# Two FFNs and the second layer's projections: fp32 operands in place of pairs of fp16 halves

## The diff under test

The two fp16 halves of each operand are gone: one fp32 tile (xf, xq, hid) takes the place of each pair, and each pair or triple of fp16 matmuls becomes one fp32 matmul. The weights of layer 1's projections are used as they were loaded. The ternary weights are written as fp32 over the raw ones. The splitting steps of ScalarE, VectorE and GpSimd are left out of the order; the order is otherwise the same.

```diff
-        def split_high(e, layer, g):
+        def move_normal(e, layer, g):
             e.wait_ge(xn_moved, ln_index(1, GTILES[g][-1]) + 1 if layer == 0 else ln_index(3, g) + 1)
-            act.copy(xhi[:, :, a:b], src).then_inc(hi2_done, 1)
-
-        def split_low(e, layer, g):
...
-            dve.tensor_tensor(xlo[:, :, a:b], src, xhi[:, :, a:b], ALU.subtract).then_inc(lo2_done, 1)
+            act.copy(xf[:, :, a:b], src).then_inc(xf_done, 1)
-        def split_hidden(e, layer, g, f):
...
-            engine.tensor_copy(hhi[0:size, f, a:b], h).then_inc(hhi_done, 1)
-            e.wait_ge(hhi_done, n + 1)
-            engine.tensor_tensor(hlo[0:size, f, a:b], h, hhi[0:size, f, a:b], ALU.subtract).then_inc(hlo_done, 1)
-        def weight_high(e, n):
...
-            act.copy(weight_halves(n)[0], RAW_W[n]).then_inc(wh_done, 1)
-        def weight_low(e, n):
...
-            pool.tensor_tensor(low, RAW_W[n], high, ALU.subtract).then_inc(wl_done, 1)
 # up0
                     for k in range(KC):
-                        for part, xs in enumerate((xhi, xlo)):
-                            last = MM(o[:, i, 0:b - a], w[:, k, f * P:f * P + size], xs[:, k, a:b],
-                                      start=(k == 0 and part == 0), stop=(k == KC - 1 and part == 1))
+                        last = MM(o[:, i, 0:b - a], w[:, k, f * P:f * P + size], xf[:, k, a:b], start=(k == 0), stop=(k == KC - 1))
 # down0
-                    e.wait_ge(hlo_done, up_index(0, g, f) + 1)
-                    for part, hs in enumerate((hhi, hlo)):
-                        last = MM(bank(DOWN_BANK[t])[0:ROWS[t], 0:DM], hs[0:size, f, COL0[t]:COL0[t] + ROWS[t]], t3[0:size, f, :],
-                                  start=(f == 0 and part == 0), stop=(f == NF0 - 1 and part == 1))
+                    e.wait_ge(hid_done, up_index(0, g, f) + 1)
+                    last = MM(bank(DOWN_BANK[t])[0:ROWS[t], 0:DM], hid[0:size, f, COL0[t]:COL0[t] + ROWS[t]], t3[0:size, f, :],
+                              start=(f == 0), stop=(f == NF0 - 1))
-            def halves_product(o, t, piece):
+            def full_product(o, t, w):
                 rows, cols = ROWS[t], slice(COL0[t], COL0[t] + ROWS[t])
-                e.wait_ge(wl_done, piece + 1)
-                high, low = weight_halves(piece)
-                terms = [(xs, k, w) for k in range(KC) for xs, w in ((xqhi, high), (xqhi, low), (xqlo, high))]
-                for i, (xs, k, w) in enumerate(terms):
-                    last = MM(o[0:rows, :], xs[:, k, cols], w[:, k, :], start=(i == 0), stop=(i == len(terms) - 1))
+                for k in range(KC):
+                    last = MM(o[0:rows, :], xq[:, k, cols], w[:, k, :], start=(k == 0), stop=(k == KC - 1))
 # up1 and down1: as up0 and down0, one fp32 matmul in place of two fp16 ones
 # ternary weights of the first FFN (GpSimd)
-                pool.tensor_scalar(q, raw, thr[0:rows, 0, i:i + 1], None, ALU.is_gt).then_inc(qstep, 1)
-                e.wait_ge(qstep, 3 * n + 1)
                 pool.tensor_scalar(less, raw, thr[0:rows, 1, i:i + 1], None, ALU.is_lt).then_inc(qstep, 1)
+                e.wait_ge(qstep, 3 * n + 1)
+                pool.tensor_scalar(raw, raw, thr[0:rows, 0, i:i + 1], None, ALU.is_gt).then_inc(qstep, 1)
                 e.wait_ge(qstep, 3 * n + 2)
-                pool.tensor_tensor(q, q, less, ALU.subtract).then_inc(qstep, 1)
+                pool.tensor_tensor(raw, raw, less, ALU.subtract).then_inc(qstep, 1)
```

More of the change, by code:

```diff
@@ L130, in build @@
         wo1_s = sb("wo1_s", [P, H1 * D1 // P, DM])
[L131 to L135, removed]
         b1c = sb("b1c", [P, NF1])
@@ L145, in build @@
         xn = sb("xn", [P, NT, DM])
-        xqhi = sb("xqhi", [P, KC, SO], F16)
-        xqlo = sb("xqlo", [P, KC, SO], F16)
-        halves0 = sb("halves0", [P, KC, 2, NR], F16)
+        xq = sb("xq", [P, KC, SO])
         stats = sb("stats", [P, NLN, 6])
@@ L152, in build @@
         mhalf = sb("mhalf", [P, 2])
-        xhi = sb("xhi", [P, KC, SO], F16)
-        xlo = sb("xlo", [P, KC, SO], F16)
+        xf = sb("xf", [P, KC, SO])
         KT1 = sb("KT1", [P, GP1, SO])
@@ L166, in build @@
         gate = cut(NFR * GN).rearrange("p (r n) -> p r n", r=NFR)
-        hhi = cut(8 * SO, F16).rearrange("p (f n) -> p f n", f=8)
         area1 = shared("area1", 7936)
@@ L197, in build @@
         cut = area3()
-        hid = cut(NFR * GN).rearrange("p (r n) -> p r n", r=NFR)
-        hlo = cut(8 * SO, F16).rearrange("p (f n) -> p f n", f=8)
+        hid = cut(NF1 * SO).rearrange("p (f n) -> p f n", f=NF1)
         on = sb("on", [P, KV0, SO])
@@ L204, in build @@
         less16 = sb("less16", [P, 2 * KC * F1 // U_PIECES], F16)
-        area2 = shared("area2", 2 * KC * F0 + NF0 * DM + 2 * KC * F1)
-        cut = area2()
[L209 to L213, removed]
+        raw1 = sb("raw1", [P, KC * F0])
+        raw2 = sb("raw2", [P, KC * F0])
+        raw3 = sb("raw3", [P, NF0 * DM])
+        raw4 = sb("raw4", [P, KC * F1])
+        raw5 = sb("raw5", [P, NF1 * DM])
+        t1, t2 = (r[:].rearrange("p (k f) -> p k f", k=KC) for r in (raw1, raw2))
+        t3 = raw3[:].rearrange("p (f d) -> p f d", d=DM)
+        u1 = raw4[:].rearrange("p (k f) -> p k f", k=KC)
+        u2 = raw5[:].rearrange("p (f d) -> p f d", d=DM)
+        area2 = shared("area2", 6 * NR + 2 * G1 * P)
+        cut = area2()
+        sizes = cut(KC * F1, F16)
         cut = area2()
@@ L282, in build @@
         xa_res = sem("xa_res")
-        hi2_done = sem("hi2_done")
-        lo2_done = sem("lo2_done")
+        xf_done = sem("xf_done")
         up_ready = sem("up_ready")
@@ L288, in build @@
         hid_done = sem("hid_done")
-        hhi_done = sem("hhi_done")
-        hlo_done = sem("hlo_done")
         down_ready = sem("down_ready")
@@ L294, in build @@
         xd_res = sem("xd_res")
-        wh_done = sem("wh_done")
-        wl_done = sem("wl_done")
-        xh_done = sem("xh_done")
         xo_moved = sem("xo_moved")
@@ L453, in split_high @@
             e.wait_ge(xn_moved, ln_index(1, GTILES[g][-1]) + 1 if layer == 0 else ln_index(3, g) + 1)
-            act.copy(xhi[:, :, a:b], src).then_inc(hi2_done, 1)
-        def split_low(e, layer, g):
-            a, b = columns(layer, g)
-            src = bank(TURN_BANK[g] if layer == 0 else 2)[:, 0:KC * (b - a)].rearrange("p (k s) -> p k s", k=KC)
-            e.wait_ge(hi2_done, 2 * layer + g + 1)
-            dve.tensor_tensor(xlo[:, :, a:b], src, xhi[:, :, a:b], ALU.subtract).then_inc(lo2_done, 1)
-        def split_hidden(e, layer, g, f):
[L464 to L472, removed]
-            engine.tensor_copy(hhi[0:size, f, a:b], h).then_inc(hhi_done, 1)
-            e.wait_ge(hhi_done, n + 1)
-            engine.tensor_tensor(hlo[0:size, f, a:b], h, hhi[0:size, f, a:b], ALU.subtract).then_inc(hlo_done, 1)
+            act.copy(xf[:, :, a:b], src).then_inc(xf_done, 1)
         UP1_BANKS = (0, 1, 3)
@@ L507, in build @@
         V_MOVES = [16 * len(value_moves(i)) for i in range(NT)]
[L511 to L524, removed]
-        def weight_high(e, n):
[L527 to L530, removed]
-            act.copy(weight_halves(n)[0], RAW_W[n]).then_inc(wh_done, 1)
-        def weight_low(e, n):
-            e.wait_ge(wh_done, n + 1)
-            high, low = weight_halves(n)
-            pool.tensor_tensor(low, RAW_W[n], high, ALU.subtract).then_inc(wl_done, 1)
         @block.sync
@@ L550, in _ @@
             loads(rawt_loaded,
-                  (raw1.rearrange("p (k f) -> p k f", k=KC), w1.rearrange("(k p) f -> p k f", p=P)),
-                  (raw2.rearrange("p (k f) -> p k f", k=KC), w2.rearrange("(k p) f -> p k f", p=P)),
-                  (raw3.rearrange("p (k f) -> p k f", f=DM)[:, 0:5, :], w3[0:640, :].rearrange("(k p) f -> p k f", p=P)),
+                  (t1, w1.rearrange("(k p) f -> p k f", p=P)),
+                  (t2, w2.rearrange("(k p) f -> p k f", p=P)),
+                  (t3[:, 0:5, :], w3[0:640, :].rearrange("(k p) f -> p k f", p=P)),
                   (raw3[0:64, 5 * DM:], w3[640:704, :]))
             loads(rawu_loaded,
-                  (raw4.rearrange("p (k f) -> p k f", k=KC), f1w1.rearrange("(k p) f -> p k f", p=P)),
-                  (raw5.rearrange("p (k f) -> p k f", f=DM), f1w2.rearrange("(k p) f -> p k f", p=P)))
+                  (u1, f1w1.rearrange("(k p) f -> p k f", p=P)),
+                  (u2, f1w2.rearrange("(k p) f -> p k f", p=P)))
             loads(x_loaded, (pick_s[:], pick), (x[:, 0:NOWN, :], x_in[WIN:SO, :].rearrange("(t p) d -> p t d", p=P)),
@@ L663, in slot @@
                 if (kind, which) in (("row", 6), ("out", 5)):
-                    e.wait_ge(lo2_done, 1)
+                    e.wait_ge(xf_done, 1)
                 if n == 0:
@@ L749, in up0 @@
                     e.wait_ge(qstep, 3 * 4)
-                    e.wait_ge(lo2_done, g + 1)
+                    e.wait_ge(xf_done, g + 1)
                     if g == 0:
@@ L797, in project @@
```

(96 more changed lines are left out.)

## The program it belongs to

```python
x = x + attn0(layernorm(x))             # 16 heads, 4 KV heads, head size 16, rope, full attention
x = x + ffn0(layernorm(x))
x = x + attn1(layernorm(x))             # 32 heads, 8 KV heads, head size 64, window of 32 keys back
x = x + ffn1(layernorm(x))

def ffn0(x):                            # d = 256, h = 704
    q = lambda w: clip(round(w / (mean(abs(w)) + 1e-8)), -1, 1)
    return (sigmoid(x @ q(w1).T) * (x @ q(w2).T)) @ q(w3).T

def ffn1(x):                            # d = 256, h = 1024
    q = lambda w: sign(w) * (abs(w) >= 0.7 * mean(abs(w)))
    return gelu(x @ q(w1).T + b1) @ q(w2).T + b2
```

## Baseline

| what | value |
|---|---|
| time, median of 3 runs (lowest to highest) | 193.87 us (193.58 to 194.35) |
| span of the profiled execution, slowest core | 191.8 us |
| spans of the 8 cores | 190.3 to 191.8 us |
| granted TensorE clock, mean of each core | 0.982 to 0.991 of full speed |
| busy: TensorE matmul / weight load | 173.4 us (90%) / 104.6 us (55%) |
| busy: VectorE | 154.2 us (80%) |
| busy: ScalarE | 102.2 us (53%) |
| busy: GpSimd | 110.1 us (57%) |
| chain that ended last, by engine | GpSimd 28%, VectorE 25%, TensorE 22%, issue 7% |

### Profiler output for the unedited kernel

How to read it: one execution, slowest core, us unless ns; L and a number is a source line. 1 busy time by engine, 2 the same in 40 slices (tenths; PEclk the granted TensorE clock), 3 DMA queues, 4 the chain that set the end, 5 groups by cost and what they waited for, 6 DMA issues and landing times.

```text
span 191.8 us, 4500 instructions; the slowest of 8 cores (190.3 to 191.8 us)
## 1 busy us (share of the span) xinstructions
PE 173.4 (90%) x1678; PEld 104.6 (55%) x1678; DVE 154.2 (80%) x340; ACT 102.2 (53%) x236; POOL 110.1 (57%) x117
## 2 busy tenths in 40 slices
PE   7379697899999999999999999999999897999974
PEld 2146573344455444345555555665555776888663
DVE  6386979986979677569789799649999999896894
ACT  2025689878898887177664832342305322345451
POOL 6143812049999999990443529887476774613110
PEclk9958999999999999999999999999999999999999
DMA  5729999999300000000000000221000220000001
GB/s 108 215 71 238 277 331 253 292 312 339 129 3 0 5 0 0 3 0 0 3 3 0 5 0 0 41 53 21 17 0 7 44 48 5 0 0 3 0 0 55
DMA packets 13684, 13.83 MB, mean 72 GB/s; under 512 B 5632, under 2 KB 12000, under 8 KB 13408
## 3 DMA queue, kind: packets, MB, share of 16 engines
q1 hardware_dynamic: 12960, 13.03, 24.2%
q10 hardware_dynamic: 704, 0.52, 1.3%
HBM read 12.24 MB, written 0.26 MB: 65 GB/s over the span
## 4 chain that ended last, share of the span: by engine, by line
POOL 28%; DVE 25%; PE 22%; issue 7%; ACT 1%; POOLq 0%; ACTq 0%; DVEq 0%
POOL work L1815 6%; POOL t L1813 6%; POOL t L1817 5%; PE psum L792 4%; PE psum L759 3%; PE psum L727 3%; DVE mneg L1426 3%; PE psum L714 2%; POOL rstd L350 2%; DVE mneg L1497 2%; PE psum L943 2%; DVE area L1576 2%; DVE area L1554 2%; POOL area L1822 2%; DVE area L1596 2%
## 5 line engine op out<-in xcount | busy, mean ns | idle before, releaser
L1223 ACT ACTIVATE area<-psum 128x320 f32<-128x320 f32 (+1 forms) x96 | 42.3, 497 | 13.9 <-PE psum L714 12.5
L1497 DVE TENSOR_REDUCE mneg<-psum 128x1 f16<-128x1024 f32 x31 | 37.1, 1220 | 9.5 <-PE psum L674 9.4
L714 PE MATMUL psum<-area 128*128 128x320 f16 (+1 forms) x96 | 27.9, 330 | 0.7 <-ACT area L1223 0.4
L727 PE MATMUL psum<-area 128*32 128x160 f32 (+1 forms) x512 | 22.3, 292 | 0.3 <-DVE thr L1439 0.3
L674 PE MATMUL psum<-area 128*128 128x512 f16 x62 | 18.5, 381 | 0.2 <-DVE mneg L1426 0.2
L727 PEld LDWEIGHTS psum<-area 128*32 128x32 f32 x512 | 12.7, 109 | 9.5 <-issue 6.1
L1813 POOL TENSOR_SCALAR t<-area,thr 128x1408 f16<-128x1408 f32 (+2 forms) x4 | 12.1, 3032 | 9.6 <-DVE thr L1439 9.5
L714 PEld LDWEIGHTS psum<-area 128*128 128x128 f16 x96 | 8.9, 96 | 15.9 <-ACT area L1223 8.4
L1830 POOL TENSOR_TENSOR area<-area 128x512 f32<-128x512 f32 (+1 forms) x11 | 14.0, 1269 | 6.2 <-DVE area L1554 5.0
L908 PE MATMUL psum<-wo_s,area 128*128 128x256 f32 x64 | 15.1, 381 | 0.2 <-ACT area L1268 0.2
L495 POOL TENSOR_TENSOR area<-area 128x512 f32<-128x512 f32 x8 | 8.4, 1048 | 11.6 <-DVE area L1590 11.6
(11 more groups left out here) (142 smaller groups left out, 417.7 us busy)
## 6 DMA issues: line engine op xcount, KB each, us to landing
area<-f1w SPq DMA_DIRECT2D x2, 1024.0 KB, 14.9
wq_s<-wq SPq DMA_DIRECT2D x1, 2048.0 KB, 12.2
wo_s<-wo SPq DMA_DIRECT2D x1, 2048.0 KB, 17.9
area<-w SPq DMA_DIRECT2D x2, 704.0 KB, 8.2
area<-x_in SPq DMA_DIRECT2D x4, 256.0 KB, 7.8
area<-vals SPq DMA_DIRECT2D x32, 32.0 KB, 1.9
area<-w SPq DMA_DIRECT2D x1, 640.0 KB, 10.6
wk_s<-wk SPq DMA_DIRECT2D x1, 512.0 KB, 6.5
```

Source lines behind the costliest of these rows:

```text
L714: MM(bank(score_bank(step, part))[:, 0:heads * group_size(step)], KT[:, j, kt * P:(kt + 1) * P], q, start=True, stop=True).then_inc(st_rea ...
L727: last = MM(psum[QD * h:QD * h + QD, 7, 0:n], V0[:, kt, GJ[r][1], :], prob0[:, step % PR, h * n:(h + 1) * n], start=(kt == 0), stop=(kt == ...
L1223: act.activation(prob0[:, step % PR, part * n:(part + 1) * n], bank(score_bank(step, part))[:, 0:n], ACT.Exp, scale=float(D0) ** -0.5).the ...
L1497: dve.tensor_reduce(mneg[:, which:which + 1], psum[:, b:b + 2, :], AX.XY, ALU.max, negate=True).then_inc(max_done, 1)
```

## On the chip

New time over old: 1.087, so slower.

The changed kernel takes 211.09 us, the median of its five executions (lowest 210.79), against 193.87 us: a ratio of 1.087, 95% interval 1.0848 to 1.0892, so 17 us slower. The profiled execution has a span of 209.0 us against 191.8 us. Executions in which the cores of a die showed a lower granted clock and took some per cent longer are left out of every ratio, interval and comparison here; the median of the changed kernel's other three is 210.84 us.

The account below looks back on a forecast made before the run. The prediction took TensorE to set the end for most of the time where the change acts. 193.9 + 13.2 - 1 + 1.5 + 5.5 - 0.5 - 2 = 210.6 us, lowered to 209.5, range 204 to 214.

Parts of the forecast that it names:

- The price of an fp32 matmul: On TensorE: fp32 costs about four fp16 passes per column, replacing only two passes in FFNs or three in projections.
- 13.2 us added by the first FFN and the first eight projections: TensorE before 132 us: up-tiles 6.0, down-products 3.8, eight projections 3.4 us; stalls absorb perhaps 1.
- 1.5 us for the six later projections: Between 132 and 170 us, VectorE busy: six more projections add 2.6 us to TensorE, of which 1.5 was counted.
- 5.5 us of new columns in the tail: At the end: the second token tile's up-tiles (8 x 0.26) and both down-products (16 x 0.21) add 5.5 us.
- 2 us saved in the tail by the splits that leave VectorE: Fewer splits before the last LayerNorm and transpose shorten the tail by about 2 us.
- 0.5 us for the long GpSimd chain up to 86 us: GpSimd's chain looks like the limit, but the transposes waited only 0.34 us at its end; 0.5 us credited.
- The rival, that freeing three engines gives back what the passes cost: TensorE's busy share hides waits on GpSimd, VectorE and ScalarE; freeing them gives 193 us; chances: same 0.02, faster 0.02.
- some more overlap: Whole kernel: an allowance taking the summed 210.6 us to a forecast of 209.5 us.

## Looking back

### Why the prediction was right, and where its terms were off

The forecast was 209.5 us (204 to 214), slower with near certainty; the kernel took 211.09. The cause is the one it named: TensorE works longer on the same products. An fp32 matmul takes as long as four fp16 ones of the same shape; it replaced two of them in the FFNs and three in the projections. The kernel before with fp16 halves and all its splitting, and only its matmuls repeated until TensorE streamed as many columns as with fp32, took 211.15 us, a ratio of 1.090 (1.087 to 1.093) against 1.087 (1.085 to 1.089) for the change itself. The Trainium skill states the count, in "FP8 and Floating Point Precision", section "TensorE Precision Notes": true FP32 takes four passes through the array, high and low halves of both operands in all four pairings. The traces agree: 0.43 us for an fp32 matmul of 256 columns, 0.11 us for an fp16 one. The old kernel's halves leave passes out by comparison: a ternary weight is exact in fp16 and has no low half, so two products are enough, and the projections drop low x low and take three.

Step by step:

- The price of an fp32 matmul, about four fp16 ones, taken from fp32 products that the kernel already had. Right: an up-tile of the first FFN went from 0.55 to 1.09 us, a projection from 1.29 to 1.72.
- 13.2 us added by the first FFN and the first eight projections, of which stalls would absorb 1. Right: from the start of the first FFN to the end of the eighth projection the changed kernel takes 55.5 instead of 43.0 us, 12.5 more. TensorE is busy 13.2 us longer there, and its idle time falls from 1.07 to 0.35 us, which is the part absorbed.
- 1.5 us for the six later projections. Over-sized: they cost nothing. From the end of the eighth projection to the last transpose of layer 1's attention both kernels take 42.1 us. With just the matmuls of those six repeated (2.6 us of TensorE) the kernel before took 1.0013 times as long (0.9993 to 1.0032), and TensorE's busy time from 133 to 170 us rose from 34.68 to 36.59 us. So even a TensorE that is busy for 94% of a stretch had room; VectorE was busy for 35.2 of the 37 us with and without them.
- 5.5 us of new columns in the tail. Right: from the first up-tile of the second token tile to the end it takes 13.4 instead of 8.0 us (195.64 to 209.0, and 183.76 to 191.8).
- 2 us saved in the tail by the splits that leave VectorE. This is the term that was mis-sized most. The tail, from the last transpose of layer 1's attention to the end, took 17.2 us before and 16.4 us with all splitting out and the old passes: 0.8 us. With the matmuls repeated it took 23.1 us with the splits kept, and 22.5 us in the changed kernel without them: 0.6 us. Up to the second token tile's first up-tile, which is where the 2 us were to be saved, the changed kernel takes 9.2 us as before (186.49 to 195.64, and 174.59 to 183.76), and 9.7 us with the matmuls repeated and the splits kept (186.35 to 196.03). The splits stood in VectorE's order ahead of a residual that TensorE was not ready to feed: with them gone, VectorE waits 1.81 us there. The first token tile's up-tiles of the second FFN lie in this part too and take twice as long in fp32; the forecast had no term for them, and by the 9.7 against 9.2 us they cost 0.5 us there.
- 0.5 us for the long GpSimd chain up to 86 us. Right: the first FFN starts 0.6 us sooner. GpSimd finished its ternary weights 3.9 us sooner (78.5 instead of 82.4 us) and then waited 3.78 us for VectorE. With only the projections in fp32, and so only their splits gone, the first FFN starts 0.5 us sooner already (89.0 against 89.5 us).
- The rival, that freeing three engines gives back what the passes cost. Wrong: with all splitting out and the old passes the kernel took 191.01 us (one execution), 2.6 us less, against 17.5 us more for the repeated matmuls. GpSimd's share of the chain of waits fell from 28% to 4% for it. With the passes of fp32 the splits are worth less still: 211.15 us with them and 211.09 us in the changed kernel without, where a cost of the fp32 form of some 0.6 us may hide a part of it (TensorE is busy 55.15 against 54.55 us up to the eighth projection). In the stretch up to the eighth projection TensorE's idle time, 1.07 us before, is 0.28 us without the splits and 0.35 us with the matmuls repeated; so either change closes most of these gaps, and both together can close them only once.

That the forecast lies so close is in part luck: the 1.5 us counted too much for the late projections and the 2 us credited in the tail nearly cancel. The terms add up to 210.6 us, 0.5 below the measured time; the further 1.1 us taken off for "some more overlap" had no term behind it, and no run shows it.

### What to carry to other kernels

Where TensorE is the bound engine, splitting an fp32 operand into fp16 halves can pay, as it did here with one factor exact in fp16: count the matmuls, two against the price of four, and let engines with time to spare do the splits. To price such a trade, take the fp32 and fp16 durations from matmuls that the kernel already has, and count them only in stretches where TensorE ends the waits. Before crediting a removed step, find the next instruction of its engine that waits for another engine: what is saved ahead of that wait is lost in it, however large the engine's share in the chain of waits is. And do not add two gains that close the same gaps of the bound engine.

### What the runs showed of the hardware

- An fp32 weight load of 128 columns shows as 190 ns in the trace and an fp16 one as 98 ns, but between back-to-back matmuls it adds no time that can be seen: an up-tile of the second FFN, 128 columns wide, took 0.44 us for 2 fp32 matmuls and 0.22 us for 4 fp16 ones, which is four to one per matmul, as at 256 columns (chain of waits, changed and before; an fp32 matmul is two records). The Trainium skill says in "TensorE: Matmul & The Clock Gate", section "Weight-path perf modes — Fast Weight Load (FWL) and DoubleRow", that fast weight load is on only when the type is not FP32. The trace agrees in so far as the fp32 loads are the slower ones.

```profile
198.54 0.44 PE psum L868 x4
...
185.26 0.22 PE psum L931 x4
```

- GpSimd's ternary steps cost the same with fp32 as with fp16 output: the comparison over 1408 elements is 3.84 us in both kernels, the subtraction 2.86 and 2.87 us.
